# Head sums of a two-layer attention kernel: the threshold for fully masked rows goes from VectorE's sum products into the mask pass

### What does this kernel compute?

```python
mask = rel_edges == 0                     # graph layers, k = 0, 1
q = jnp.einsum('bnd,fd->bnf', x, Wq[k]) + bq[k]
kk = jnp.einsum('bnd,fd->bnf', x, Wk[k]) + bk[k]
scores = jnp.einsum('bof,bif->boi', q, kk) / SCALE
scores = jnp.where(mask, -10000000000.0, scores)
attn = jnp.where(mask, 0.0, jax.nn.softmax(scores, axis=2))
ctx = jnp.einsum('bod,ed->boe', jnp.einsum('boi,bid->bod', attn, x), Wc[k])
x = layer_norm(x + ctx, ln_g[k], ln_b[k])
...
scores = jnp.einsum('bnhd,bmhd->bhnm', q, k) * scale     # eight heads of 32
scores = jnp.where((adj == 0)[:, None, :, :], -jnp.inf, scores)
attn = jax.nn.softmax(scores, axis=-1)
h = jnp.einsum('bhnm,bmhd->bnhd', attn, v).reshape(b, n, d) @ Wo + bo
y = h + x                                                # and a layer norm of y
```

### What was edited?

The minimum that the mask pass keeps for each row now starts from 1e28 (`NONE_LEFT`) where it started from 3e38. Job R takes the reciprocal of the heads' sums directly, with no product of a comparison before it. In the graph layers the product of comparison and reciprocal becomes a maximum with 0.5 before the reciprocal.

```diff
-ALL_MASKED = 1e28
-BIG = 3e38
+NONE_LEFT = 1e28
+SUM_FLOOR = 0.5
...
                 dve.tensor_tensor_reduce(out=masked_s[:, r], in0=ps_s[r % 2][:], in1=m[:, r], scale=-scale,
-                                         scalar=BIG, op0=ALU.add, op1=ALU.min,
+                                         scalar=NONE_LEFT, op0=ALU.add, op1=ALU.min,
                                          accum_out=nm[:, n, r:r + 1]).then_inc(masked, 1)
...
-                    heads = slice(4 * g, 4 * g + 4)
-                    dve.scalar_tensor_tensor(sum_f[:], nm_h[:, heads], ALL_MASKED, sum_h[:, heads],
-                                             ALU.is_lt, ALU.mult).then_inc(sum_f_ready, 1)
-                    dve.wait_ge(sum_f_ready, G + 1)
                     dve.wait_ge(done["RB"], FIRST + G)
-                    dve.reciprocal(r_h[:], sum_f[:]).then_inc(r_h_ready, 1)
+                    dve.reciprocal(r_h[:], sum_h[:, 4 * g:4 * g + 4]).then_inc(r_h_ready, 1)
...
-                        dve.reciprocal(rinv_l[:], sum_l[:, l]).then_inc(rinv_ready, 1)
-                        dve.wait_ge(rinv_ready, L + 1)
-                        dve.scalar_tensor_tensor(r_l[:], nm_l[:, l], ALL_MASKED, rinv_l[:], ALU.is_lt,
-                                                 ALU.mult).then_inc(r_l_ready, 1)
+                        dve.tensor_scalar(some_l[:], sum_l[:, l], SUM_FLOOR, None, ALU.max).then_inc(some_ready, 1)
+                        dve.wait_ge(some_ready, L + 1)
+                        dve.reciprocal(r_l[:], some_l[:]).then_inc(r_l_ready, 1)
```

More of the change, by code:

```diff
@@ L158, in graph_attention @@
         sum_h = sb("sum_h", [P, H, NT])
-        rinv_l = sb("rinv_l", [P, NT])
+        some_l = sb("some_l", [P, NT])
         r_l = sb("r_l", [P, NT])
-        sum_f = sb("sum_f", [P, 4, NT])
         r_h = sb("r_h", [P, 4, NT])
@@ L216, in graph_attention @@
         stacked = [sem(f"stacked{c}") for c in range(DC)]
-        rinv_ready, r_l_ready = sem("rinv_ready"), sem("r_l_ready")
-        sum_f_ready, r_h_ready, r_wide_ready = sem("sum_f_ready"), sem("r_h_ready"), sem("r_wide_ready")
+        some_ready, r_l_ready = sem("some_ready"), sem("r_l_ready")
+        r_h_ready, r_wide_ready = sem("r_h_ready"), sem("r_wide_ready")
         rb_ready, ot_ready = sem("rb_ready"), sem("ot_ready")
```

### What did one profiled run look like?

How to read it: one execution, slowest core, us unless ns; L and a number is a source line. 1 busy time by engine, 2 the same in 40 slices (tenths; PEclk the granted TensorE clock), 3 DMA queues, 4 the chain that set the end, 5 groups by cost and what they waited for, 6 DMA issues and landing times.

```text
span 1444.7 us, 31678 instructions
## 1 busy us (share of the span) xinstructions
PE 1244.0 (86%) x9440; PEld 859.5 (59%) x9440; DVE 1084.1 (75%) x2801; ACT 886.4 (61%) x2018; POOL 488.8 (34%) x338
## 2 busy tenths in 40 slices
PE   4557989899898988989899898989989898998886
PEld 3335657566665766656576565657656665766553
DVE  3455868878777887768787687978768787787686
ACT  2124666666665766656666666667666666666674
POOL 1323224342442325235232532523253252324320
PEclk9888999999999999999999999999999999999999
DMA  6145152351614325152342416233241623423130
GB/s 174 30 102 117 30 131 74 73 145 29 156 47 120 83 69 136 30 157 58 102 102 65 123 44 159 57 103 102 65 123 44 160 58 87 116 50 96 44 89 30
DMA packets 177437, 129.38 MB, mean 90 GB/s; under 512 B 107904, under 2 KB 161152, under 8 KB 177408
## 3 DMA queue, kind: packets, MB, share of 16 engines
q1 hardware_dynamic: 175248, 121.15, 33.0%
q0 software_dynamic: 2160, 7.87, 2.1%
HBM read 61.87 MB, written 25.17 MB: 60 GB/s over the span
## 4 chain that ended last, share of the span: by engine, by line
PE 65%; DVE 16%; DMA 7%; issue 5%; POOL 4%; ACT 2%; SPq 1%; DVEq 0%; ACTq 0%; POOLq 0%
PE ps_j L642 29%; PE ps_t L655 15%; PE ps_s L628 5%; PE ps_s L634 5%; DMA xt<-ys 5%; PE ps_j L743 4%; PE ps_j L760 4%; DVE masked_s L881 3%; POOL ys L524 3%; DVE y_l L978 2%; DVE y_l L1025 2%; DVE sum_f L988 2%; DVE stats_L L901 1%; POOL ys L522 1%; PE ps_j L751 1%
## 5 line engine op out<-in xcount | busy, mean ns | idle before, releaser
L655 PE MATMUL ps_t<-ident,probs 128*128 128x128 f32 x2560 | 402.4, 281 | 66.6 <-ACT probs L793 65.8
L793 ACT ACTIVATE probs<-masked_s,nm_h 128x512 f32<-128x512 f32 x512 | 367.7, 718 | 128.8 <-DVE nm_h L881 126.3
L655 PEld LDWEIGHTS ps_t<-ident,probs 128*128 128x128 f32 x2560 | 303.4, 143 | 180.2 <-issue 117.9
L799 ACT ACTIVATE pt_h<-ps_t 128x512 f32<-128x512 f32 x376 | 221.7, 590 | 236.0 <-PE ps_t L655 234.7
L881 DVE CUSTOM_DVE_ANT_0 masked_s<-ps_s,mask_h 128x512 f32<-128x512 f32 x512 | 342.0, 684 | 28.4 <-PE ps_s L634 18.5
L634 PE MATMUL ps_s<-stack 128*128 128x512 f16 x512 | 198.1, 387 | 16.8 <-DVE nm_h L881 13.3
L509 POOL TENSOR_TENSOR rstd_L<-var_eps_L,minus_half 128x4 f32<-128x4 f32 x32 | 32.8, 1024 | 504.7 <-DVE var_eps_L L911 504.7
L642 PE MATMUL ps_j<-xw,pt_l 128*128 128x256 f16 x1536 | 185.8, 273 | 7.9 <-issue 5.2
L642 PE MATMUL ps_j<-xt,wq 128*128 128x512 f16 x384 | 106.5, 419 | 83.5 <-DMA xt<-ys 80.6
L642 PEld LDWEIGHTS ps_j<-xw,pt_l 128*128 128x128 f16 x1536 | 147.8, 98 | 42.6 <-issue 10.6
L743 PE MATMUL ps_j<-pt_h,v 128*32 128x256 f32 x2048 | 123.6, 382 | 0.0
(11 more groups left out here) (97 smaller groups left out, 1745.0 us busy)
## 6 DMA issues: line engine op xcount, KB each, us to landing
stack<-bounce SPq DMA_DIRECT2D x256, 128.0 KB, 3.4
bounce<-parts SPq DMA_DIRECT2D x32, 512.0 KB, 3.0
adj_t<-adj_dram SPq DMA_DIRECT2D x31, 512.0 KB, 4.8
x<-x_dram SPq DMA_DIRECT2D x16, 512.0 KB, 4.5
mask_a<-mask_a SPq DMA_DIRECT2D x16, 512.0 KB, 3.1
mask_h<-mask_a SPq DMA_DIRECT2D x64, 128.0 KB, 2.0
out_dram<-y_f POOLq DMA_DIRECT2D x15, 512.0 KB, 4.4
pt_h<-l_wq SPq DMA_DIRECT2D x2, 256.0 KB, 4.4
```

Source lines behind the costliest of these rows:

```text
L655: last = pe.transpose(ps_t[r % 2][:, t], probs[:, r, t * P:(t + 1) * P], ident[:])
L793: act.activation(probs[:, r], masked_s[:, r], ACT.Exp, bias=nm[:, n, r:r + 1], scale=-1.0, accum_out=total[:, n, r:r + 1]).then_inc(exps, 1)
L799: act.activation(dst, ps_t[r % 2][:], ACT.Copy).then_inc(copied_act, 1)
```

### How fast was the old version?

| what | value |
|---|---|
| time, median of 3 runs | 1442.22 us (1438.9 to 1444.72) |
| time of the profiled execution | 1446.51 us |
| span in the trace | 1444.7 us |
| busy: TensorE (PE) | 1244.0 us, 86% |
| busy: VectorE (DVE) | 1084.1 us, 75% |
| busy: ScalarE (ACT) | 886.4 us, 61% |
| busy: GpSimd (POOL) | 488.8 us, 34% |
| mean granted clock of TensorE | 0.947 of full speed |
| chain that ended last: PE / DVE / DMA | 65% / 16% / 7% of the span |
| of it `DVE sum_f L988` | 2% of the span |
| line 988, 32 times: min / median / max | 163 / 2002 / 2222 ns |

### What was expected?

The prediction took TensorE to bound the kernel over a turn, standing still 2.54 us at the first reciprocal job. 1442 - 24 (earlier resumption) - 8 (clock) gave 1410 us, range 1392 to 1430 us.

### Faster or slower?

The kernel now needs 2.9% less time.

| | before | after |
|---|---|---|
| median time | 1441.67 us (4 runs) | 1399.38 us (4 runs, 1399.02 to 1400.44) |
| ratio | | 0.9707, 95% interval 0.9687 to 0.9728 |
| span in the trace | 1444.7 us | 1397.2 us |
| busy: TensorE | 1244.0 us | 1221.5 us |
| busy: VectorE | 1084.1 us | 1025.0 us |

The span fell by 47.5 us. Two entries make up all of it: 65.8 - 40.7 = 25.1 us less waiting for exponentials, and 1244.0 - 1221.5 = 22.5 us less busy time for the same 9440 matmuls. The second is clock. The time at half clock can be estimated from the mean granted clock as span x (1 - mean) x 2: 153 us before, 98 us after. Half of that difference is 27 us, had TensorE worked through all of it.

A forecast was written before the change was run, and what follows sets the result against it.

The forecast's parts named there:

- The product is held up by GpSimd and not by its own work: Line 988, first reciprocal job: product takes 2.00 us against 0.163 us shortest, ending with GpSimd's subtraction; removal saves VectorE about 1.9 us.
- The reciprocal that is left will not be a victim: Reciprocal job: the 0.25 us reciprocal ran beside GpSimd's next product without being held up, so it should not become a victim.
- TensorE resumes about 1.6 us earlier, 24 us in all: First reciprocal job: ScalarE's copy still stands ahead; near 0.9 of 2.54 us idle stays; 24 us over about 15 turns.
- The second job is worth nothing: Second reciprocal job of a turn: held up likewise, but TensorE waits 3.28 us for DMA `xt<-ys` behind it; no gain.
- The graph layers and the mask constant are worth nothing: Graph layers: two short instructions replace two short ones (0.173 and 0.163 us); mask pass only changes a constant; no gain.
- A third of the clock loss comes back, 8 us: Behind the first job's stall, granted clock 0.50: a shorter stall may avoid some; a third counted, 8 us.
- a full avoidance: Avoiding all half clock behind the first job's stall: about 1.7 us a turn by the windows from 512 to 518 us.
- The way to the other side: Reciprocal or new maximum held by GpSimd instead, graph layers waiting too: 32 waits of about 0.5 us, 1458 us; slower: 0.03.

### Why was the prediction right, and which term was too small?

The main cause: in a fixed spot of every loop turn one tiny product on VectorE, over 16 values a partition, was held up until GpSimd's running operation ended. It took 2.00 us for 0.16 us of work. The change takes that product out. With the product put back alone, and the rest of the change kept, the kernel took 1443.5 us, the time of before; with it put back only in the first of the turn's two reciprocal jobs 1442.7 us; only in the second 1399.2 us. The kernel before took 1446.0 us beside these runs.

The steps of the prediction, one by one:

- **The product is held up by GpSimd and not by its own work.** It holds. In the trace of before 29 of the 32 products began beside a running GpSimd operation, and each ended 0.03 to 0.04 us behind that operation, also the two that began late in one and took only 0.19 and 1.29 us; the three that met none took 0.16 to 0.17 us. No run moved GpSimd's operation away from there.
- **The reciprocal that is left will not be a victim.** It holds: 0.241 to 0.254 us in all 32 executions after, 29 of them beside a running GpSimd operation. A useless reciprocal of 0.95 us in front of it was not held either.
- **TensorE resumes about 1.6 us earlier, 24 us in all.** It holds, and for the reason given, a copy of ScalarE that stands ahead of the next exponential: TensorE resumes 1.46 us behind the start of this copy before and after, and the copy moved up by 1.70 us. That is 1.70 us a turn (2.54 to 0.84 us), and 25.1 us less waiting for exponentials over the run.
- **The second job is worth nothing.** It holds: its product alone, held for 2.22 us, left the time at 1399.2 us, as TensorE waits 3.28 us for the DMA there anyway.
- **The graph layers and the mask constant are worth nothing.** It holds within some 5 us: with both kept and the product back, the ratio to before was 0.9987 (0.9964 to 1.0011). The new maximum took 0.160 to 0.167 us there.
- **A third of the clock loss comes back, 8 us.** This term was too small, and it is why the prediction of 1410 us lay 11 us high. TensorE's busy time fell by 22.5 us between the two traces; by the median times some 17 us are left for it, since the traced execution of before took 4.8 us more than the median. What a full avoidance would be worth had been put at 1.7 us a turn, about 25 us in all, which was near. What failed is the third: over 13 loop turns 58 us at half clock stood at the 2.54 us stalls, in 12 of the turns, and behind the 0.84 us stalls there was none. The prediction gave no ground for a third. The turn at 508 us, from which it read the size, was also not typical: it has 3.4 us at half clock, while five of the 13 have 6.8 us at this stall and 6.8 us more at the wait for the DMA, and take some 87.3 us. And it had nothing for the wait for the DMA, where half clock came in 6 turns before (38 us) and in 12 after (41 us). These two errors nearly cancelled, which was luck: 58 + 38 - 41 is 55 us at half clock, or 27 us of time if TensorE works through it.

Why the clock fell at the DMA wait in some turns and not in others is read only as a pattern: in the kernel before, the wait of 3.28 us at 549 us was followed by 1.00, the one a turn later by 0.50. After the change 12 of the 13 turns have the fall, but a short one, 3.4 us each. No run here varies that by itself.

The way to the other side that the prediction named was a new victim. It was a real danger, though not where the change put the maximum: the very maximum that the graph layers now use took 0.165 us there, where no GpSimd operation runs, and 2.00 us when it was put into the heads' job. That kernel took 1443.6 us. Moving the comparison out of the heads' job paid because no operation of a held kind took its place; with a reciprocal of 0.95 us in its place the kernel took 1416.3 us, between the two.

The Trainium skill, page "SBUF — State Buffer", section "SBUF: two separate sides", states that VectorE and GpSimd share a pair of ports as an exclusive lock for a whole instruction, and that VectorE needs it in a 2-port performance mode or, against a GpSimd operation that reads SBUF, with two SBUF inputs. The trace agrees for the product, which has two SBUF inputs and ended 0.03 to 0.04 us behind GpSimd's operation. The page "Vector Engine (DVE) Microarchitecture Reference" of the Trainium skill, section 5.1, lists `tensor_scalar` among the operations for which such a mode is enabled. The two kernels with a maximum in the product's place, one with its number in the instruction and one with it in a column of SBUF, agree with that: either maximum was held at 2.00 us (median).

Left open: whether a `tensor_scalar` from SBUF to SBUF that runs at the lower rate would be held. Both forms that were tried need about 0.5 ns an element, half of what the mask pass over PSUM needs. So the runs show which operations are held and until when; that the double rate is what makes the maximum one of them is not shown.

### What carries over to other kernels?

When a tiny VectorE instruction has a median of microseconds and a minimum of 0.16 us, compare its end with the end of what GpSimd runs at that moment; the profile books such a hold as busy time of VectorE, and the list of waits names only what stands behind it (here ScalarE's 40.0 us for `r_h`). Take the held operation out or use one that is not held; a replacement by an equally small operation of a held kind gains nothing. Price the removal only where it lengthens the wait of the engine that bounds the kernel: here one of two holds of 2.0 and 2.2 us was worth 42 us and the other nothing. Where TensorE's stall ends at half clock, read several turns before pricing the clock.

### What did the runs show of the hardware?

- A maximum over 16 fp32 values a partition, SBUF to SBUF, one tensor input: 0.165 us alone, 2.0 to 2.2 us when it began 0.16 to 0.19 us behind the start of a GpSimd `tensor_tensor` of 2.13 or 2.36 us. It ended some 0.03 us behind GpSimd's operation.
- A reciprocal beside the same GpSimd operations: 0.25 us for 16 and 0.946 us for 128 values a partition, 6.3 ns for each further value, in none of 29 cases each held. The mask pass over PSUM and one SBUF tile also ran beside them unheld (0.68 to 0.69 us).
- A comparison value from a column in SBUF made the same maximum 0.06 us longer than one in the instruction (0.224 against 0.165 us).
- Idle times of 0.84 and 1.49 us of TensorE at the first job were followed by the full clock in all 13 loop turns, one of 2.54 us by half clock in 12 of 13 (10 or 11 of 13 in the kernels with a held operation put back there).
